# One core: routing shares applied in the first expert stage, three batches' gathers placed there, two attention operations moved to VectorE

**Profile.** The page is one execution under the profiler, slowest core; times in us unless marked ns, Lnnn a source line. Parts: engine busy times, 40 slices in busy tenths (PEclk is TensorE's granted clock), DMA queues, the critical chain, the costliest instruction groups (busy, mean ns, idle before and its releaser), DMA issues. The chain is left out here.

```text
span 1469.5 us, 27762 instructions
## 1 busy us (share of the span) xinstructions
PE 1248.0 (85%) x7917; PEld 811.4 (55%) x7971; DVE 906.4 (62%) x2890; ACT 712.9 (49%) x1370; POOL 856.9 (58%) x1056
## 2 busy tenths in 40 slices
PE   5999993999999258988988899689999399988876
PEld 2565652777777034555545455346566277666653
DVE  5777763222222479999999997368777434346646
ACT  1111110666666048988988888411111066556550
POOL 1476664444444776777777742136666557777761
PEclk9999997999999579999999999879999799999998
DMA  9993323899898311111111100033233378899985
GB/s 367 394 400 127 110 90 121 254 300 296 284 298 272 107 41 47 37 50 36 41 45 36 43 7 1 21 144 110 92 111 121 110 246 279 263 316 361 355 312 176
DMA packets 111701, 250.54 MB, mean 170 GB/s; under 512 B 23184, under 2 KB 56592, under 8 KB 110224
## 3 DMA queue, kind: packets, MB, share of 16 engines
q0 software_dynamic: 43008, 127.71, 25.3%
q1 hardware_dynamic: 61136, 106.47, 21.4%
q10 hardware_dynamic: 7488, 15.57, 3.2%
HBM read 134.58 MB, written 115.08 MB: 170 GB/s over the span
## 5 line engine op out<-in xcount | busy, mean ns | idle before, releaser
L253 POOL DMA_INDIRECT sorted_x<-r_xn,rows x256 | 257.7, 1007 | 188.3 <-DVE rows L353 102.4
L761 POOL DMA_INDIRECT results<-e_y,e_dest x192 | 187.0, 974 | 78.8 <-issue 46.0
L796 PE MATMUL e_p_u<-up,e_xT 128*128 x1536 | 209.0, 280 | 6.2 <-ACT e_hT L852 4.8
L796 PEld LDWEIGHTS e_p_u<-up,e_xT 128*128 128x128 f32 x1536 | 190.1, 195 | 11.6 <-issue 11.1
L1340 DVE TENSOR_REDUCE a_mx<-a_p_s 128x2 f32<-128x512 f32 x256 | 172.3, 682 | 14.7 <-PE a_p_s L1595 13.0
L788 PE MATMUL e_p_x<-ident,e_xt 128*128 128x128 f32 x768 | 128.9, 292 | 60.6 <-DMA e_xt<-sorted_x 58.1
L859 ACT ACTIVATE e_y<-e_p_y 128x512 f32<-128x512 f32 x192 | 114.7, 597 | 115.2 <-PE e_p_y L811 62.5
L492 ACT ACTIVATE r_hT<-r_p_g 128x512 f32<-128x512 f32 x60 | 35.8, 597 | 274.7 <-PE r_p_u L524 274.7
L1494 ACT ACTIVATE a_prob<-a_p_e 128x512 f32<-128x512 f32 x256 | 148.8, 606 | 8.7 <-PE a_p_e L1606 4.6
L788 PEld LDWEIGHTS e_p_x<-ident,e_xt 128*128 128x128 f32 x768 | 83.3, 144 | 125.8 <-DMA e_xt<-sorted_x 72.4
L841 ACT ACTIVATE e_xT<-e_p_x 128x512 f32<-128x512 f32 x192 | 114.4, 596 | 71.6 <-PE e_p_x L788 60.5
(11 more groups left out here) (209 smaller groups left out, 2316.6 us busy)
## 6 DMA issues: line engine op xcount, KB each, us to landing
sorted_x<-r_scratch SPq DMA_DIRECT2D x48, 528.0 KB, 16.5
e_xt<-sorted_x POOLq DMA_DIRECT2D x96, 264.0 KB, 4.3
e_xt<-sorted_x SPq DMA_DIRECT2D x96, 264.0 KB
e_dn<-in_dn SPq DMA_DIRECT2D x384, 64.0 KB, 3.3
results<-e_y POOLq DMA_DIRECT2D x96, 256.0 KB, 3.6
yk<-results ACTq DMA_DIRECT2D x24, 512.0 KB
up<-in_up SPq DMA_DIRECT2D x2, 4096.0 KB, 20.4
up<-in_up SPq DMA_DIRECT2D x8, 1024.0 KB, 5.1
```

The source lines that it names most:

```text
L253: pool.indirect_dma_start(io.sorted_x[:, :], bass.IndirectOffsetOnAxis(ap=st.rows[:, k, t:t + 1], axis=0), xn[:, t, :], None).then_inc(sca ...
L761: pool.indirect_dma_start(io.results[:, :], bass.IndirectOffsetOnAxis(ap=dest[:, i:i + 1], axis=0), y[p % 4][:, j, :], None).then_inc(y_ou ...
L796: last = nc.tensor.matmul(p_u[b][:, j * P:(j + 1) * P], xT[b][:, j, c, :], st.up[:, ds(at[j] + c * 2 * F, 2 * F)], start=(c == 0), stop=(c ...
```

**Starting point.**

- device time, median of 3: 1477.63 us (1475.01 to 1477.64)
- profiled execution, own time / span: 1471.32 us / 1469.5 us
- PE (TensorE) busy: 1248.0 us, 85%
- DVE (VectorE) busy: 906.4 us, 62%
- ACT (ScalarE) busy: 712.9 us, 49%
- POOL (GpSimd) busy: 856.9 us, 58%
- gathers `a_yk<-results` in attention: 128, 126.9 us on GpSimd, 992 ns each
- a VectorE operation on 128x2 (L61): 0.16 us
- first maximum of attention: 527.60 us after the start

**Reference program.**

```python
x = x + 0.5 * ffn(layernorm(x))      # 16 x 256 tokens of 256
x = x + attention(layernorm(x))      # 16 heads, 8 key heads, head dim 16
x = x + 0.5 * ffn(layernorm(x))      # the same weights again

def ffn(x):                          # E = 64 experts, F = 64, K = 4
    logits = x @ router_w
    scores = softmax(logits)
    _, idx = top_k(logits + router_bias, K)
    top = take(scores, idx); top = top / top.sum()
    routed = sum over the K chosen e: top[e] * (silu(x @ wg[e]) * (x @ wu[e])) @ wd[e]
    shared = sum over 2: (silu(x @ swg) * (x @ swu)) @ swd
    return routed + shared
```

**Modification.** In the first routing stage each group's shares are computed at once (with a tanh: exp(x) = (1+tanh(x/2))/(1-tanh(x/2))) and travel with the scattered rows in the four columns that held result rows. The first expert stage picks each slot's share (`shares`) and multiplies it into the hidden values, and the same stage gathers and adds the results of the first three batches (`add_early`, 24 gathers). The gathers of the other 13 batches add straight into the residual stream, and the additions by VectorE (`combine`) go. The sum of the turned halves and the key copies move from GpSimd to VectorE, and one of six copies of transposed queries and keys from ScalarE to VectorE.

```diff
                     root(g // 2 + 1)
+                if first_layer:
+                    pool.wait_ge(shared_out, g + 1)
                 pool.wait_ge(rows_ready, g + 1)
...
+            def shift_group(g):
+                its = chosen[:, :, g * GT:(g + 1) * GT]
+                link(nc.vector.tensor_reduce(best[:, 0:GT], its.rearrange("p k t -> p t k"), AX.X, ALU.max))
+                nc.vector.tensor_tensor(its, its, best[:, 0:GT].unsqueeze(1).broadcast_to([P, K, GT]),
+                                        ALU.subtract).then_inc(routed, 1)
+            def share_group(g):
+                th, tot_g = ex[:, :, g * GT:(g + 1) * GT], tot[:, 0:GT]
+                v.wait_ge(ex_done, g + 1)
+                link(nc.vector.tensor_scalar(under, th, -1.0, 1.0, ALU.mult, ALU.add))
+                link(nc.vector.reciprocal(under, under))
+                link(nc.vector.scalar_tensor_tensor(th, th, 1.0, under, ALU.add, ALU.mult))
+                link(nc.vector.tensor_reduce(tot_g, th.rearrange("p k t -> p t k"), AX.X, ALU.add))
+                link(nc.vector.tensor_scalar(tot_g, tot_g, 2.0, None, ALU.mult))
+                link(nc.vector.reciprocal(tot_g, tot_g))
+                nc.vector.tensor_tensor(xn[:, g * GT:(g + 1) * GT, D + K:XW].rearrange("p t k -> p k t"), th,
+                                        tot_g.unsqueeze(1).broadcast_to([P, K, GT]), ALU.mult).then_inc(shared_out, 1)
             def owners():
...
                 v.wait_ge(consts_in, 16 * len(st.consts))
-                nc.vector.tensor_copy(xn[:, :, D + K:XW], st.result_rows[:, :, :])
                 for g in range(NG):
...
                     take_logits(g)
+                    shift_group(g)
                     if g:
...
                     gate(g, 2)
+                    share_group(g)
                     take_rows(g)
...
                 take_logits(NG - 1)
-            shift_logits()
+            if late:
+                shift_logits()
             add_shared(groups - 1, 0)
             owners()
-            shares()
+            if late:
+                shares()
             add_shared(groups - 1, 1)
...
                 nc.scalar.activation(hT[g % 2][:, c, :], p_g[c % 2][:, :], ACT.Silu).then_inc(silu_done, 1)
+            def tangents(g):
+                act.wait_ge(routed, g + 1)
+                its = slice(g * GT, (g + 1) * GT)
+                nc.scalar.activation(ex[:, :, its], chosen[:, :, its], ACT.Tanh, scale=0.5).then_inc(ex_done, 1)
...
                 silu(g, 1)
+                if first_layer:
+                    tangents(g)
                 silu(g, 2)
...
                     keep_logits(g + 1)
-            exponentials()
+            if late:
+                exponentials()
...
         y_ready = m.sem(n + "y_ready")
-        if scatters:
-            ours = [m.sb(n + f"ours{i}", [P, 2, K]) for i in range(2)]
+        ours = [m.sb(n + f"ours{i}", [P, 2, K]) for i in range(2)]
+        if not scatters:
+            share = [m.sb(n + f"share{i}", [P, 2]) for i in range(4)]
+            share_link = m.sem(n + "share_link")
+        else:
             offs = [m.sb(n + f"offs{i}", [P, 2, K]) for i in range(2)]
...
                     pool.wait_ge(xT_done, s - 4 + 3)
+                    pool.wait_ge(share_link, 3 * (s - 4) + 2)
                 pool.dma_start(xt[s % 4][:, :, :], src[:, s, :, :]).then_inc(x_in[s % 4], 16)
...
                 pool.dma_start(slots_out[p, :, :, :], y[p % 4][:, :, :]).then_inc(y_out[p % 4], 16)
+            def add_early(t, k):
+                g, b = t // GT, t // TB
+                if k == 0:
+                    for q in range(4):
+                        pool.wait_ge(y_out[q], bounds[g] // 8 * 16)
+                wait(pool, st.got_rows[t % (2 * TB)], (b // 2 * K + k) * 16)
+                pool.indirect_dma_start(st.x[:, t * D:(t + 1) * D], None, io.results[0:bounds[g] * P, :],
+                                        bass.IndirectOffsetOnAxis(ap=st.rows[:, k, t:t + 1], axis=0),
+                                        compute_op=ALU.add).then_inc(st.got_rows[t % (2 * TB)], 16)
...
                         take_x(p + 7)
+                    i = (p - bounds[0] // 2 - 4) // 2
+                    if p % 2 == 0 and 0 <= i < AHEAD * TB * K:
+                        add_early(*((i % GT, i // GT) if i < GT * K else (GT + i % TB, (i - GT * K) // TB)))
             for q in range(4):
...
-            def gate(p, b):
-                if real(p):
+            def gate(p, b, q):
+                if real(p) and not scatters:
+                    v.wait_ge(silu_done, p + 3)
+                    v.wait_ge(share_link, 3 * p + 3)
+                    for j in range(2):
+                        last = nc.vector.scalar_tensor_tensor(h[b][:, j, :], sg[b][:, j, :], share[q][:, j:j + 1],
+                                                              p_u[b][:, j * P + F:(j + 1) * P], ALU.mult, ALU.mult)
+                    last.then_inc(h_done, 1)
+                elif real(p):
                     v.wait_ge(silu_done, p + 3)
...
                     nc.vector.tensor_copy(hT[q][:, :], p_h[q % 2]).then_inc(hT_copied, 1)
+            def shares(s, q):
+                if real(s) and not scatters:
+                    b = q % 2
+                    v.wait_ge(x_in[q], (s - q) * 4 + 16)
+                    nc.vector.tensor_tensor(ours[b][:, :, :], xt[q][:, :, D:D + K],
+                                            st.tag[:, ds(2 * s, 2)].unsqueeze(2).broadcast_to([P, 2, K]),
+                                            ALU.is_equal).then_inc(share_link, 1)
+                    v.wait_ge(share_link, 3 * s + 1)
+                    nc.vector.tensor_tensor(ours[b][:, :, :], ours[b][:, :, :], xt[q][:, :, D + K:XW], ALU.mult).then_inc(share_link, 1)
+                    v.wait_ge(share_link, 3 * s + 2)
+                    nc.vector.tensor_reduce(share[q][:, :], ours[b][:, :, :], AX.X, ALU.add).then_inc(share_link, 1)
...
                 keep_hidden(s - 2, (q + 2) % 4)
-                gate(s - 1, 1)
+                gate(s - 1, 1, (q + 3) % 4)
+                shares(s, q)
                 destinations(s, q)
                 keep_hidden(s - 1, (q + 3) % 4)
-                gate(s, 0)
+                gate(s, 0, q)
+                shares(s + 1, q + 1)
                 destinations(s + 1, q + 1)
...
         cleared = m.sem(n + "cleared")
-        got = [m.sem(n + f"got{i}") for i in range(R)]
-        combined = m.sem(n + "combined")
+        got = st.got_rows
         stats_done = m.sem(n + "stats_done")
...
-            def add_turned(p, j):
+            def first_rest(p, j):
                 if there(p):
-                    pool.wait_ge(turned, 2 * p + j + 1)
-                    pool.tensor_tensor(out=qk[j][:, :, :], in0=turn_c[j][:, :, :, :].rearrange("p h a d -> p h (a d)"),
-                                       in1=turn_s[j][:, :, :, :].rearrange("p h a d -> p h (a d)"), op=ALU.add).then_inc(qk_ready, 1)
-
-            def first_rest(p, j):
-
-                if there(p):
-
-                    pool.wait_ge(qk_ready, 2 * p + j + 1)
-                    pool.tensor_tensor(out=parts[j][:, NH:NQK, K1, :], in0=qk[j][:, NH:NQK, :].unsqueeze(2).broadcast_to([P, NKV, 3, HD]),
-                                       in1=one[:, :].unsqueeze(1).unsqueeze(1).broadcast_to([P, NKV, 3, HD]),
-                                       op=ALU.mult).then_inc(k_part1, 1)
                     pool.wait_ge(k_part1, 2 * p + j + 1)
...
-            def take(b, par, ks):
-
-                if there(b):
-                    if ks[0] == 0:
-                        wait(pool, combined, TB * K * (b - 1))
-                    for k in ks:
-                        for j in range(TB):
-                            t = TB * b + j
-                            pool.indirect_dma_start(yk[TB * par + j][:, k, :], None, io.results[0:NX * P, :],
-                                                    bass.IndirectOffsetOnAxis(ap=st.rows[:, k, t:t + 1], axis=0))\
-                                .then_inc(got[TB * par + j], 16)
+            def take(b, par, k):
+                if there(b) and b >= AHEAD:
+                    for j in range(TB):
+                        t = TB * b + j
+                        wait(pool, got[TB * par + j], (b // 2 * K + k) * 16)
+                        pool.indirect_dma_start(X[:, t * D:(t + 1) * D], None, io.results[0:NX * P, :],
+                                                bass.IndirectOffsetOnAxis(ap=st.rows[:, k, t:t + 1], axis=0),
+                                                compute_op=ALU.add).then_inc(got[TB * par + j], 16)
             def stage(s, par):
-                take(s + 3, 1 - par, (0, 1, 2))
-                add_turned(s + 1, 0)
+                take(s + 3, 1 - par, 0)
                 first_rest(s + 1, 0)
-                add_turned(s + 1, 1)
-                take(s + 3, 1 - par, (3,))
+                take(s + 3, 1 - par, 1)
                 third_parts(s + 1, 0)
```

(50 more changed lines are left out.)

**After the run.** Run time went down by 1.3%.

The changed kernel takes 1455.9 us (median of 4, 1452.73 to 1463.4) where the kernel before takes 1476.79 us: the ratio is 0.9867, with a 95% interval of 0.9828 to 0.9907, so it is 1.3% faster. The time lies inside the range of 1424 to 1463 us, and the gain is 21 us where 36 us were forecast. The profiled execution took 1463.4 us, the longest of the four.

What follows compares the result with a forecast made beforehand. Bounds differ by stage: VectorE, then TensorE, in attention; TensorE in the first experts, with DMA engines at 0.92. The prediction summed 1477.6 - 27 - 15 + 4 + 5 to 1441 us, between 1424 and 1463 us.

Steps and rivals of the forecast that it cites:

- the rest of attention: Attention batches: VectorE loses 4.5 us of additions, gains at most 2.9 us; 1.7 us off each of 16 batches, 27 us.
- filling: Start of attention: with three batches gathered earlier the root runs near 487 us instead of 500.26 us; 15 us gained.
- routing: First routing stage: eight groups get nine small VectorE operations each, about 0.2 us apiece, mostly hidden; 4 us charged.
- experts: First experts: 24 gathers of 128 KB, 10 us if nothing hides them, plus small VectorE work; 5 us charged.
- The strongest way to end slower: Experts: adding gathers double DMA bytes, longer VectorE turns, about 50 us; attention returns 15 plus 12; about 1500 us; slower 0.07.

**Why the prediction came out near, and where it missed.**

The main cause of the gain is the start of attention, with a smaller part from its middle. From the first clearing to the first maximum attention takes 29.9 us, before 48.3 us: 18.4 us. The middle, between the first and the last maximum, gives 12.1 us. The first two stages take 13.2 us back. That leaves about 17 us in the changed stretches of the profiled executions; the medians differ by 21 us.

The forecast of 1441 us was also added up wrongly: 1477.6 - 27 - 15 + 4 + 5 is 1444.6 us, a gain of 33 us and not 36. The measured 1455.9 us lies in the upper part of the range. The terms missed by +15 us (the rest of attention), -3 us (filling), +1.5 us (routing) and +3 us (experts), so all but the filling were too hopeful.

- **The filling of attention, forecast at 15 us.** Right in mechanism and a little small: 18.4 us. The forecast put the root near 8 us after the barrier; it ran 6.1 us after the first clearing, before 21.0 us. With the early gathers put back into attention alone, the filling took 57.0 us and the whole kernel 1478.94 us, 0.28% slower than the kernel before (0.08% to 0.49%) and 23 us slower than the changed kernel. So within the new form of the gathers their early placing is worth 27 us of filling, and without it the change gains nothing. The forecast gave a part of the shorter filling to the sums and key copies that left GpSimd: with those two put back there the filling took 30.8 us, so they give it only 0.9 us.
- **Attention, forecast at 1.7 us per batch and 27 us in all.** This step failed in its size: 0.8 us per middle stage (25.4 to 24.7 us) and 12.1 us in all. The reckoning of VectorE's work was near: 4.8 us went and 2.5 us came. Taking the rest as a gain down to TensorE's 22.8 us was wrong, for three reasons. First, the stage does not fall below 24.0 us even with every gather of attention left out, with TensorE busy for 95%. Second, relieving either of the two busy engines alone gives little: with the maxima cut from 0.68 to 0.42 us, 4.3 us less VectorE work per batch, the stages still took 24.15 us, and with a good part of the projections left out, TensorE at 85%, they took 24.4 us. Before the change the stage was 25.4 us, so there were 1.4 us to win and not 1.7. Third, the adding gathers took half of that back, 0.7 us per stage: about half of it for the addition itself, by the run whose gathers only copied (24.35 us), and half for any gather. How much the copy moved from ScalarE adds or takes, no run tells.
- **The issue of a gather on GpSimd, taken as unchanged.** It went from 0.99 to 1.59 us, which no row of before could show. What kept it from sinking the change is that the sums and key copies had left GpSimd: with those two put back there and all else as in the changed kernel, the stages took 28.9 us and the kernel 1516.7 us, 61 us more than the changed kernel. The forecast counted that move only as a shorter chain in the filling, and as a cost on VectorE; it had no term for what it is worth in the middle of attention.
- **The routing stage, charged with 4 us.** It cost 5.5 us (5 to 9 us over seven profiles of the same new code, against one of before): a group takes about 0.6 us longer (the rows of the groups are ready every 26.7 us, before 26.1 us), and the first is ready 1.6 us later. Most of the nine operations did hide.
- **The first experts, charged with 5 us.** The stage took 7.7 us more. With no early gathers but all the rest, it took 2.2 us more (224.6 against 222.4 us), so some 5.5 us are the 24 gathers (4 to 9 us over the six profiles that have them), beside which the DMA engines are at 0.99 and TensorE waits for its rows (28.1 us after, 11.4 us before, weight loads and matmuls added up).
- **The strongest way to end slower** asked for a longer turn of VectorE per pair in the experts, with 15 us from the filling and only 12 us from the rest of attention. The longer turn did not come: with VectorE's 0.7 us of new work the pairs ahead of the early gathers keep their 2.22 us. The 12 us did come, 12.1 us measured: the rival had attention better than the forecast. Its other charge, adding gathers that cost the DMA engines more than their bytes, is real: in the middle of attention the DMA share is 0.30 with adding and 0.15 with plain gathers at the same 43 GB/s.

The Trainium skill, in Perfetto Trace Analysis, section Identifying the Most-Contended Engine, says that matmul busy time is no good measure of how close TensorE is to its peak, because matmuls are pipelined, and takes the arithmetic done against the peak and the busy share of the weight loads instead. In this case the matmul share was 90% before and the weight loads' 50%. With the gathers or half of the maxima's work gone the stage shortened only until the matmul share stood at 94 to 95%, with the weight loads' at 55%: here the matmul share was the one that stood near its end, though no run shows that TensorE itself had no room left.

Small VectorE operations on the maxima also grew. Two calls of one line in one stage of the changed kernel, the first while GpSimd computes the third parts (its line stands first), the second between two issues of gathers:

```profile
703.64 1.26 POOL L1317 TENSOR_TENSOR a_parts<-a_rest,a_parts 128x256 bf16<-128x256 f32 x1
...
704.38 0.56 DVE L1414 TENSOR_TENSOR a_mrest<-a_mx,a_mparts 128x16 f32<-128x16 f32 x1
...
716.47 0.18 DVE L1414 TENSOR_TENSOR a_mrest<-a_mx,a_mparts 128x16 f32<-128x16 f32 x1
```

The Trainium skill, SBUF — State Buffer, section Who interferes with whom, says that a VectorE instruction with two inputs in that memory contends with a GpSimd instruction that reads it. The trace agrees, 0.56 against 0.18 us for the same subtraction. In the middle of attention the four small operations on the maxima, two such subtractions and two casts of one input, come to 30.8 us after (26 times), 23.6 us before (25 times), 0.48 us more per batch. Without the gathers they take 18.9 us, and with gathers that only copy 19.3 us (26 times each): 0.9 us less per batch than in the changed kernel, in the two runs whose stages are 0.7 and 0.35 us shorter. So these longer operations are a candidate for a part of what the adding gathers cost; no run took them away by themselves.

**What to carry to other kernels.**

When one engine is busy for 94% of a stage and the next for 90%, taking 2 us from the first can win little more than the step to the second, less the waits between them: here 0.8 us per stage: look for the floor by removing work from each engine in turn before a gain per batch is multiplied by the number of batches. A gather that adds on its way in is not free on the engine that issues it, so whatever else that engine does for the critical chain should move away first. Work placed ahead of a barrier, into a stage that can nearly hide it, pays where the stage behind has to fill a pipeline: here 4 to 9 us in the experts bought 27 us.

**What the runs showed of the hardware.**

An indirect gather of 128 rows of 1 KB that adds into its destination takes 1.54 to 1.89 us on GpSimd in the changed kernel, one that only writes 0.94 to 1.28 us in the kernel before. Over the kernel the adding form brings 12288 more packets in GpSimd's queue for 128 gathers, 96 per gather, at equal bytes, and doubles the DMA engines' busy share in attention from 0.15 to 0.30. A second addition into a tile waits for the landing of the first: 2.23 us at the start of attention in the run with no early gathers, and 0.64 and 0.63 us for the next two pairs.

The tanh of the shares brought no table load on ScalarE between the group's silu operations: the trace shows table loads of 1.28 us each, six after and eight before, and none of the six lies between 24.3 and 540.4 us. The two that went stood ahead of the exponentials at 225 us and of the experts' silu at 259 us.
